# A third attention product begun while the last context tile is awaited, and the steps of tiles 2 to 7 written out anew

## What was changed

In TensorE's program, the product of token tile 2 begins in bank 6 (5 context tiles) before the waits for the last context tile, so tile 2 no longer waits for an earlier residual. The transposes of tiles 0 and 1 go to bank 2 in place of bank 6. The pieces of tiles 2 to 4 are put in another order, tiles 5 to 7 are written out by `step`, and the loop begins with tile 8. On ScalarE and VectorE only the banks that are read change.

```diff
--- before.py
+++ after.py
@@ -261,6 +261,12 @@
             src = ps[:, 6 + n % 2, :].rearrange("p (k c) -> p k c", k=KD)
             return src, [t[:, :, 2 * n * P:2 * (n + 1) * P] for t in (yT_hi, yT_lo)]
 
+        AHEAD_BANK = 6
+
+        def turn_bank(i):
+
+            return 2 if below(i, 2) else T_BANKS[0]
+
         NG = NT // 2
 
         def weights(n, part):
@@ -542,7 +548,7 @@
                 act.wait_ge(y2T_ready, i + 1)
                 if not below(i, 2):
                     act.wait_ge(logits_ready, i - 1)
-                nc.scalar.activation(y2T[:, b, 0, :, :], ps[:, T_BANKS[0], 0:D].rearrange("p (k t) -> p k t", k=KD),
+                nc.scalar.activation(y2T[:, b, 0, :, :], ps[:, turn_bank(i), 0:D].rearrange("p (k t) -> p k t", k=KD),
                                      ACT.Copy).then_inc(y2T_hi_done, 1)
 
             def norm2(i, b):
@@ -786,8 +792,9 @@
             def residual(i, b):
 
                 row = xr[:, bass.ds(i, 1), :].rearrange("p a d -> p (a d)")
+                bank = AHEAD_BANK if below(i, 3) and i == 2 else C_BANKS[b]
                 dve.wait_ge(c_ready, i + 1)
-                nc.vector.scalar_tensor_tensor(out=row[:, 0:D], in0=ps[:, C_BANKS[b], 0:D], scalar=C_UNSCALE, in1=row[:, 0:D],
+                nc.vector.scalar_tensor_tensor(out=row[:, 0:D], in0=ps[:, bank, 0:D], scalar=C_UNSCALE, in1=row[:, 0:D],
                                                op0=ALU.mult, op1=ALU.add).then_inc(x1_done, 1)
                 dve.wait_ge(x1_done, i + 1)
                 nc.vector.memset(held[:, :], 0.0)
@@ -806,7 +813,7 @@
 
             def y2T_low(i, b):
                 dve.wait_ge(y2T_hi_done, i + 1)
-                nc.vector.tensor_tensor(y2T[:, b, 1, :, :], ps[:, T_BANKS[0], 0:D].rearrange("p (k t) -> p k t", k=KD),
+                nc.vector.tensor_tensor(y2T[:, b, 1, :, :], ps[:, turn_bank(i), 0:D].rearrange("p (k t) -> p k t", k=KD),
                                         y2T[:, b, 0, :, :], ALU.subtract).then_inc(y2T_lo_done, 1)
 
             def route():
@@ -1044,7 +1051,8 @@
 
             def attend(i, b, tiles):
 
-                if 0 in tiles and not below(i, 2):
+                bank = AHEAD_BANK if below(i, 3) and i == 2 else C_BANKS[b]
+                if 0 in tiles and not below(i, 3):
                     pe.wait_ge(x1_done, i - 1)
                 for j in tiles:
                     r = P if j < NF else REST
@@ -1052,7 +1060,7 @@
                     if j == NF and not below(i, 2):
                         products = [(p_hi, ctxn_hi[:, j, :]), (p_lo, ctxn_rest[0:REST + LEFT, :])]
                     for m, (left, right) in enumerate(products):
-                        ins = nc.tensor.matmul(ps[:, C_BANKS[b], 0:D], left[0:right.shape[0], j, bass.ds(i * P, P)], right,
+                        ins = nc.tensor.matmul(ps[:, bank, 0:D], left[0:right.shape[0], j, bass.ds(i * P, P)], right,
                                                start=j == 0 and m == 0, stop=j == NS - 1 and m == len(products) - 1)
                 if NS - 1 in tiles:
                     ins.then_inc(c_ready, 1)
@@ -1062,7 +1070,7 @@
                 if not below(i, 1):
                     pe.wait_ge(y2T_lo_done, i)
                 for k in range(KD):
-                    ins = nc.tensor.transpose(ps[:, T_BANKS[0], k * P:(k + 1) * P], y2[:, b, k * P:(k + 1) * P], ident[:, :])
+                    ins = nc.tensor.transpose(ps[:, turn_bank(i), k * P:(k + 1) * P], y2[:, b, k * P:(k + 1) * P], ident[:, :])
                 ins.then_inc(y2T_ready, 1)
 
             def logits(i, b):
@@ -1091,7 +1099,7 @@
                 pe.wait_ge(seen_ready, NT)
                 nc.tensor.matmul(count_ps, ones16[:, :], seen[:, NT, :], start=True, stop=True).then_inc(counts_ready, 1)
 
-            EARLY = NF - 1
+            EARLY, AHEAD = NF - 1, 5
             pe.wait_ge(exp_done, NF)
             pe.wait_ge(w_ready, KH + 3)
             bias_products()
@@ -1100,6 +1108,7 @@
             pe.wait_ge(ctxn_ready, EARLY)
             attend(0, 0, range(EARLY))
             attend(1, 1, range(EARLY))
+            attend(2, 0, range(AHEAD))
             pe.wait_ge(p_lo_ready, NS)
             pe.wait_ge(p_lo_pool_ready, NS)
             pe.wait_ge(ctxn_ready, NS)
@@ -1114,20 +1123,27 @@
                 y2_transposes(s - 1, 1 - u)
                 attend(s, u, range(10, NS))
 
-            attend(2, 0, range(7))
+            attend(2, 0, range(AHEAD, NF))
             y2_transposes(0, 0)
             pe.wait_ge(rest_ready, 80)
-            attend(2, 0, range(7, NS))
+            attend(2, 0, range(NF, NS))
+            attend(3, 1, range(5))
             logits(0, 0)
             y2_transposes(1, 1)
-            attend(3, 1, range(5))
+            attend(3, 1, range(5, 10))
             logits(1, 1)
-            attend(3, 1, range(5, 8))
-            ranks(0)
-            attend(3, 1, range(8, 10))
             y2_transposes(2, 0)
             attend(3, 1, range(10, NS))
-            with pe.Fori(1, NT // 4) as h:
+            attend(4, 0, range(4))
+            ranks(0)
+            logits(2, 0)
+            attend(4, 0, range(4, 10))
+            ranks(1)
+            y2_transposes(3, 1)
+            attend(4, 0, range(10, NS))
+            for s in range(5, 8):
+                step(s, s % 2)
+            with pe.Fori(2, NT // 4) as h:
                 for m in range(4):
                     step(4 * h + m, m % 2)
             fold_products(0)
```

## What the kernel has to compute

```python
def xattn(enc, dec):                       # enc: 1 x 1601 x 256, dec: 1 x 2048 x 256
    a_t = softmax(einsum('bed,btd->bet', enc, dec), axis=-1)
    return einsum('bet,bed->btd', a_t, enc)

def ffn(x, gate_w, gate_b, expert_w, expert_b, out_w, out_b):
    logits = xt @ gate_w + gate_b          # 2048 x 8
    idx = argmax(logits, axis=-1)
    sel = (xt @ expert_w[idx] + expert_b[idx])
    return sel @ out_w + out_b

x = x + tanh(g_xattn[0]) * xattn(ctx_1024, layernorm(x))
x = x + tanh(g_ffn[0]) * ffn(layernorm(x), ...)
```

## Baseline

| | |
|---|---|
| time, median of 3 | 228.33 us (228.25 to 228.71) |
| span of the profiled execution | 227.3 us |
| TensorE matmul busy | 206.0 us (91%), 1582 instructions |
| VectorE busy | 164.7 us (72%) |
| GpSimd busy | 159.2 us (70%) |
| ScalarE busy | 115.8 us (51%) |
| attention matmuls (L1055), share of the chain that ended last | 26% |
| score matmuls (L972), share of that chain | 20% |

### Profiler output for the unedited kernel

One profiled execution on the slowest core, in us unless ns is written; L12 is line 12 of the kernel. 1 busy time (PEld: TensorE's weight loads), 2 busy tenths in 40 slices (PEclk: granted clock), 3 DMA queues, 4 the chain that ended last, 5 costly groups with the idle time before them and its releaser, 6 DMA issues.

```text
span 227.3 us, 5456 instructions
## 1 busy us (share of the span) xinstructions
PE 206.0 (91%) x1582; PEld 146.5 (64%) x1582; DVE 164.7 (72%) x501; ACT 115.8 (51%) x180; POOL 159.2 (70%) x203
## 2 busy tenths in 40 slices
PE   1999989999999998978999999999999998899940
PEld 1975434444444445866889889889988886576620
DVE  1699587888999989886876766766677946688720
ACT  2265695778777667815244333433355366455300
POOL 1348958979999766995867887787878300677773
PEclk9999999999999999999999999999999999999995
DMA  6978000000000500010304303135901244565210
GB/s 172 373 231 270 2 3 1 0 0 0 0 0 0 181 4 0 27 36 0 94 3 142 111 31 116 38 125 139 210 26 47 73 117 119 159 199 160 102 63 0
DMA packets 17333, 19.16 MB, mean 84 GB/s; under 512 B 2948, under 2 KB 15715, under 8 KB 17316
## 3 DMA queue, kind: packets, MB, share of 16 engines
q1 hardware_dynamic: 15172, 14.46, 22.1%
q0 software_dynamic: 1872, 4.22, 5.3%
q10 hardware_dynamic: 272, 0.26, 0.5%
HBM read 13.18 MB, written 6.33 MB: 86 GB/s over the span
## 4 chain that ended last, share of the span: by engine, by line
PE 63%; POOL 10%; DVE 10%; SPq 4%; DMA 4%; issue 4%; ACT 3%; POOLq 1%; DVEq 0%; ACTq 0%
PE ps L1055 26%; PE ps L972 20%; PE ps L1170 6%; PE ps L1031 3%; POOL cT_hi L370 3%; SPq L324 2%; DMA xr<-in_x_dram 2%; DVE smax L693 2%; POOL p_lo L374 2%; ACT prob L512 2%; PE ps L1165 2%; DMA p_lo<-sorted_rows 2%; SPq L325 2%; PE ps L1065 2%; POOL cT_lo L372 1%
## 5 line engine op out<-in xcount | busy, mean ns | idle before, releaser
L1055 PE MATMUL ps<-cT_hi,p_hi 128*128 128x256 f16 x208 | 56.2, 272 | 2.3 <-POOL p_lo L374 1.4
L1055 PE MATMUL ps<-cT_hi,p_lo 128*128 128x256 f16 x194 | 52.8, 272 | 0.0
L1055 PE MATMUL ps<-cT_lo,p_hi 128*128 128x256 f16 x194 | 52.8, 272 | 0.0
L468 POOL DMA_INDIRECT out_dram<-p_lo x23 | 22.7, 989 | 22.5 <-DVE p_lo L890 18.2
L512 ACT ACTIVATE prob<-ps,nbias 128x2048 f32<-128x2048 f32 (+1 forms) x13 | 25.6, 1967 | 16.2 <-DVE nbias L696 12.7
L448 POOL TENSOR_SCALAR stage<-stage 128x512 f32<-128x512 f32 x16 | 23.8, 1488 | 13.3 <-ACT p_hi L532 8.2
L693 DVE TENSOR_REDUCE smax<-ps 128x2048 f32 (+2 forms) x12 | 27.5, 2291 | 5.2 <-PE ps L972 5.1
L972 PE MATMUL ps<-yT_hi,cT_hi 128*128 128x512 f16 (+1 forms) x104 | 28.7, 379 | 1.4 <-ACT prob L512 1.0
L972 PE MATMUL ps<-yT_hi,cT_lo 128*128 128x512 f16 (+1 forms) x104 | 28.6, 379 | 0.0
L972 PE MATMUL ps<-yT_lo,cT_hi 128*128 128x512 f16 (+1 forms) x104 | 28.6, 379 | 0.0
L515 ACT ACTIVATE p_hi<-prob 128x2048 f32 (+2 forms) x13 | 24.8, 1911 | 1.3
(11 more groups left out here) (159 smaller groups left out, 461.6 us busy)
## 6 DMA issues: line engine op xcount, KB each, us to landing
stage<-in_L_ffn_expert_w_t_dram SPq DMA_DIRECT2D x8, 512.0 KB, 4.2
p_lo<-sorted_rows SPq DMA_DIRECT2D x23, 129.5 KB, 2.4
xr<-in_x_dram SPq DMA_DIRECT2D x3, 512.0 KB, 6.7
ctx<-in_ctx_dram SPq DMA_DIRECT2D x1, 1536.0 KB
sorted_rows<-empty SPq DMA_DIRECT2D x9, 129.5 KB, 5.9
stage<-in_ctx_t_dram SPq DMA_DIRECT2D x1, 768.0 KB, 9.0
stage<-in_ctx_t_dram SPq DMA_DIRECT2D x1, 577.0 KB, 9.6
xr<-in_x_dram SPq DMA_DIRECT2D x2, 256.0 KB, 4.3
```

The lines of the kernel that those rows point to most:

```text
L468: nc.gpsimd.indirect_dma_start(out_rows, bass.IndirectOffsetOnAxis(ap=srt_id[:, s, R_ID:R_ID + 1], axis=0), srt[:, s, 0:D], None, bounds_c ...
L1055: ins = nc.tensor.matmul(ps[:, C_BANKS[b], 0:D], left[0:right.shape[0], j, bass.ds(i * P, P)], right, start=j == 0 and m == 0, stop=j == N ...
```

## On the chip

Slower: a run takes 0.53% more time than it did.

| | before | with the change |
|---|---|---|
| time, median of 13 | 228.31 us (228.08 to 229.87) | 229.85 us (228.27 to 231.89) |
| ratio of the times | | 1.0053, 95% interval 1.003 to 1.0075 |
| span of the profiled execution | 227.3 us | 227.9 us |
| TensorE matmul busy | 206.0 us | 206.8 us |
| attention matmul, mean of one | 272 ns | 276 ns |

The change makes the kernel slower by 0.5%, about 1.2 us (0.0053 of 228.3). The ratio is one of means; the two medians lie 1.54 us apart. One of the change's thirteen executions, of 231.89 us, counts as slow and stays out of the ratio. The change's executions also spread more widely than those of the kernel before.

What follows compares the result with a forecast made beforehand. The prediction took TensorE to bound the kernel, with waits for VectorE at the new order: 228.33 us before, plus 1.1 at logits(2) and 0.3 at logits(3), gave 229.7 us, range 228.7 to 230.6 (slower 0.77).

Steps and rivals of the forecast that it cites:

- The wait for the last context tile closes, at no cost: TensorE's 1.39 us gap at 98.75: 15 matmuls of tile 2 (1.64 us) fill it, ending about 0.1 us late.
- The lead: TensorE, when tile 2's product is done, is about 1.3 us ahead of the kernel before.
- The second gap, TensorE's wait of 1.17 us for VectorE ahead of logits(1), swallows the lead: At 108.05: VectorE doesn't follow TensorE, so the second logits still wait until about 107.9 and the time won is lost.
- way to a faster time: VectorE's 0.55 and 0.65 us operations beside GpSimd shrink, residual and choices run 1.5 us sooner: about 227.4 us; faster 0.13.
- The new stop ahead of logits(2): Late ranks(0) delays VectorE's split of tile 2; TensorE stands still from 110.8 to about 113.5, 1.1 us later than before.
- Another 0.3 us up to logits(3): ranks(1), behind ten context tiles, delays logits(3) in the same way but more mildly: an estimated 0.3 us.
- the sum: Whole kernel: 228.33 us before, plus 1.1 us at logits(2) and 0.3 us at logits(3), gives 229.7 us.
- Downstream everything follows TensorE: After logits(3): TensorE bounds as before with the same work; the route, sorted loads and slots follow it; no further term.

## Looking back

### Why the time came out as predicted, and by another way

The main cause of the measured 0.5% is the fall of TensorE's clock behind one long stop that the new order makes. ranks(0), the small product that VectorE needs to place tile 0, was put behind the rest of tile 3 and four context tiles of tile 4, and logits(2), the gate's product of tile 2, right behind ranks(0). In VectorE's fixed order the split of tile 2, which logits(2) needs, comes after the placing of tile 0. So TensorE stands still for 2.56 us. Behind the stop the granted clock is 0.53 over 3.5 us, which is nearly all at the lower of its two levels (1.2 GHz in place of 2.4), and logits(3) comes at 118.57 us in place of 117.14. Filling the stop with transposes that nobody reads left the wait for VectorE where it was (logits(2) at 112.25 both times), kept the clock at 1.00, and brought the ratio to the kernel before from 1.0053 to 0.9991. The longer straight code is not the cause: with the steps of tiles 4 to 7 written out and nothing else changed the ratio was 0.9979.

- **The wait for the last context tile closes, at no cost: right.** The prediction had 15 matmuls fill a gap of 1.39 us and end 0.1 us late. They end with no wait left, and the products that waited start at 98.75 us, as before. The lead was undersized: the prediction put it at 1.3 us, its own terms (1.64 less 0.1) give 1.5, and TensorE ended the product of tile 2 1.66 us earlier (its last matmul started at 102.69 in place of 104.35). With this part alone taken back, the kernel took 231.07 us, ratio 1.0087.
- **The second gap, TensorE's wait of 1.17 us for VectorE ahead of logits(1), swallows the lead: wrong.** The prediction held that VectorE doesn't follow, as its residual of tile 2 had waited for TensorE by only 0.15 us. That residual came 0.23 us earlier, from 104.76 to 104.53, and this small step was enough. In the kernel before, the last tiny operation of tile 2's statistics started at 106.43 us, inside a two-input operation of GpSimd (106.33 to 107.48), and took 1.07 us; with the change it started at 106.19, just ahead, and took 0.16. The second gap vanished and logits(1) ran at 106.91. With VectorE held back by 0.34 us that operation took 0.99 us again, and TensorE waited 1.17 us ahead of logits(1), as before. In its way to a faster time the prediction let other small operations beside GpSimd shrink, those of 0.55 and 0.65 us; they measured 0.27 and again 0.65. It had overlooked the one of 1.07 us. That way also took for granted that the lead would last; it ended at the new stop.
- **The new stop ahead of logits(2): right in kind and length, wrong in where it ends.** Predicted: from 110.8 to 113.5, 2.7 us long, so that logits(2) comes 1.1 us later than before. Measured: 2.56 us long, but it began at 109.7, since the second gap was gone, and ended at 112.25, 0.14 us before the time at which logits(2) ran in the kernel before. With VectorE held back by 0.34 us it ended at 113.30, near the forecast. With ranks(0) put ahead of four context tiles the stop shrank to 1.28 us and the kernel took 227.45 us, ratio 0.9944.
- **Another 0.3 us up to logits(3): oversized.** In an execution of nearly the same program (six one-column writes of VectorE added) in which the clock stayed up, logits(2) ran at 112.25 and logits(3) at 117.14, against 112.39 and 117.14 before: 0.14 us.
- **The term that the sum lacked: the clock.** The prediction's 1.1 + 0.3 us was waiting; in truth waiting came to nothing against the kernel before, and the fall of the clock cost 1.4 us (118.57 less 117.14). That the sum of 1.4 us lies near the measured 1.2 is luck: a term of waiting that did not come, and a fall of the clock that was not in the sum.
- **Downstream everything follows TensorE: right up to the folded weights, not in the slots.** The first folded product starts 1.55 us later than before, but TensorE reaches the last slot only 0.75 us later: the kernel before lost 0.86 us there to a wait for a sorted slot, and the profiled execution of the change did not.

The clock does not fall in every execution. Of the change's twelve behind the ratio, five have a mean granted clock of 0.985 or 0.986 and take 228.27 to 229.00 us, and seven have 0.978 to 0.984 and take 229.69 to 231.02. The first group lies close to the kernel before (228.31), the second 1.4 to 2.7 us above it; the median falls into the second. The division by the mean clock is a weak sign, as an execution of the kernel before on another chip has 0.984 too and takes 228.73 us. Stronger signs are the two traces, one with the fall and one without, and the filled stop, with which no execution took more than 229.12 us. Of the seven only the quickest was profiled: that the clock fell in the other six is argued, not seen, and what puts the group as a whole 1.8 us above the first (230.5 against 228.7), where the fall itself costs 1.4, stays open. The Trainium skill, "TensorE: Matmul & The Clock Gate", section "What's actually happening", says that the gate watches how busy the array was, in a rhythm that isn't tied to the kernel's start; by that rule, the same stop can be punished in one execution and not in the next. The traces agree: of two stops in the same place, of 2.56 and 2.50 us, the granted clock was 0.53 behind the one and 1.00 behind the other. So do two stops of 2.44 us ahead of logits(2): the clock fell behind that of the kernel with the first gap left open, and stayed at 1.00 behind that of the kernel with VectorE held back by 0.34 us. What decides between them, no run here shows.

That VectorE's small operation ends with GpSimd's is also what the Trainium skill states, in "SBUF — State Buffer", section "Who interferes with whom": a VectorE instruction with two inputs in SBUF shares a read path with a GpSimd instruction that reads SBUF, and the one that comes second waits. The trace agrees in three places: 106.43 + 1.07 = 107.50 against GpSimd's 107.48 in the kernel before, and 107.52 against 107.50 and 112.91 against 112.89 with VectorE held back. It doesn't agree everywhere. With the change a two-input operation of VectorE (both in SBUF) started at 110.13 us, as GpSimd went from one operation (until 110.18) to the next (110.15 to 111.64); it took 0.65 us in place of 0.21, and ended at 110.78 with neither.

### What to carry to other kernels

When a gap is filled on the engine that bounds, look for its next dependence on a slower partner, and don't put the small product that starts the partner's chain directly ahead of the product that needs its end: here 12 matmuls' difference in the place of one pair was worth 1.1% (ratios 0.9944 against 1.0053). By the ratio of the filled stop (0.9991) about 0.6% of it is the clock and 0.5% the waiting. Two gaps of 1.4 and 1.2 us are not the same as one of 2.6 us: count what the clock may take behind the long one (1.4 us here), and look at several executions, as it may fall in some and not in others. Where the stop can't be avoided, work that nobody needs can be cheaper than standing still.

### What the runs showed of the hardware

- Behind a stop of 2.56 us in an otherwise full stream of matmuls, the granted clock stayed at 1.00 for 1.4 us more (112.25 to 113.7), then was 0.50 until 117.1. Behind a stop of 2.44 us (first gap left open) matmuls took 0.42 us from 115.1 to 118.3, beginning 1.3 us after the stop. But behind stops of 2.50 and 2.44 us (VectorE held back by 0.05 and by 0.34 us) it stayed at 1.00, as it did behind stops of 1.28 us (ranks moved forward) and 1.39 and 1.17 us (before). Each of these is one execution. At the low level matmuls of 256 columns started 0.21 us apart in place of 0.11.
- Six writes of one column by VectorE behind a 256-column operation added 0.05 us in all; one statistics operation of 256 columns in their place added 0.34 us.
- A shift of VectorE by 0.34 us made TensorE wait 1.17 us more ahead of logits(1) and reach logits(2) 1.05 us later, as it moved one operation of 0.16 us into the span of a GpSimd operation, where it took 0.99 us.
